# GpSimd normalises the output rows itself; the linear stage's normalisation in a three-operand form

## The chip, the cores and the metric

One core of a Trainium2 chip. The metric is the time of one execution on the device in microseconds (us). Five engines run their own queues and wait for each other by semaphores: TensorE (PE in the profile, its weight loads PEld), VectorE (DVE), ScalarE (ACT), GpSimd (POOL) and SyncE (SP), which here issues the DMAs.

## The reference

Sixteen sequences of 512 rows of 128 numbers pass a linear attention and then a two-layer local attention with a gated feed-forward part. Each of the two halves is wrapped alike: its input is layer-normalised, its output is layer-normalised, and the sum with the input goes on.

```python
x = x + _layernorm(_L0_attn_ref(_layernorm(x), Wq, Wk, Wv, Wo))
x = x + _layernorm(_L0_ffn_ref(_layernorm(x), wqkv, ..., w2, b2))

def _layernorm(x, axis=-1, eps=1e-05):
    m = jnp.mean(x, axis=axis, keepdims=True)
    v = jnp.var(x, axis=axis, keepdims=True)
    return (x - m) / jnp.sqrt(v + eps)
```

The second output normalisation, that of the feed-forward half, is what the kernel calls "out"; that of the linear half it calls "attn". All of this is in 32-bit floats at the places in question.

## The kernel before

**Tiles.** An item is one of the 16 sequences. Its 512 rows are four tiles of 128 rows: SBUF tensors such as x_fin are [128 partitions, 4 tiles, 128 columns]. An item passes four stages: linear, layer 0, layer 1 and out. Several items are under way at once: while item n is normalised for output, items n+1 and later are in the stages before.

**Order.** Nothing is scheduled at run time. Each step (a kind, a layer, a tile, an item) has a time in the table TIMES, to which STARTS adds that of its stage and item; order_of sorts each engine's steps by these times. Within an engine the steps run strictly in that order, and each waits for semaphores of what it needs. PSUM banks are dealt out by the same numbers (banks_of, on the tensor table alone).

**The output rows.** VectorE's add_ffn (L1256) of layer 1 writes x_fin. ln_out takes statistics (L1055, L1059, L1061); GpSimd's r_out raises variance + eps to the power -0.5 into ln_rstd_out (L1342); VectorE's norm_out subtracts the mean and multiplies (normed, L1072, four operations, in place); SP's bring fetches the kept input rows to x_back; GpSimd's add_out adds x_fin to x_back (L1358); SP's store writes the result to the device's memory. norm_out stood at 467281 in VectorE's table, add_out at 499926 in GpSimd's, some 33 us apart.

**The linear stage's rows.** norm_attn calls the same normed, from a PSUM bank to att_rows (y_cols in the trace); GpSimd's add_mid (L1352) adds them.

**Steps around them.** On VectorE and ScalarE each tile of each layer has: the squares of q and k (ScalarE, qk_rows L935), their sums per head (VectorE, qk_sum L1174, qk_ss L1176), a first guess of the reciprocal root (ScalarE, L943, L945), one step of refinement (VectorE, L1183 to L1189, to qk_rnorm), the rotation (VectorE L1200 and L1204, then GpSimd's sum L1391 and scaling L1394), the transposes (TensorE L745, copied by ScalarE to qk_cols, L863), the scores (TensorE L765, their maxima VectorE s_low L1216, their exponentials ScalarE probs L977, divided by GpSimd L1404), transposes of these (TensorE L779, ScalarE probs_t L863). In the linear stage TensorE's sums over earlier rows are L649 to L660, GpSimd divides by the denominators (L1382) and spreads q over slots (L1373), TensorE's scores are L677 and VectorE masks them (L1154). s_rden, x_att and the like are small results on VectorE between these.

## Time and profile before

| | |
|---|---|
| Time, median of 3 runs (lowest, highest) | 1743.78 us (1741.53, 1743.99) |
| The profiled execution's own time | 1742.44 us |
| Its span in the profile | 1740.5 us |
| TensorE busy | 1495.4 us, 86% |
| VectorE, ScalarE, GpSimd busy | 79%, 78%, 65% |
| Mean granted clock of TensorE | 0.955 of full speed |
| Instructions at L1072 on VectorE | 64 for x_fin, 64 for y_cols |

The span runs from the first to the last recorded instruction; the execution's own time has 1.9 us more around it. A share of busy time is a mean over the whole span. "Idle before" is the time an engine stood still in front of an instruction, with what ended the wait.

### The profile page before, as it was taken

To read this page: it belongs to the slowest core of one execution; us is meant where nothing else is said; L and a number is where in the kernel's file an instruction comes from. 1 tells how busy PE (TensorE), PEld (TensorE's weight loads), DVE (VectorE), ACT (ScalarE), POOL (GpSimd) and SP (SyncE) were. 2 spreads that over 40 slices of the span, in tenths; PEclk is the share of its full clock that TensorE was granted. 3 is DMA by queue.
4 is the path that set the end of the run, shared out by engine and by line. 5 is a ranking of instruction groups with operands and counts; after the bars stand their busy time and mean duration, and the time that the engine had idled before them with its cause. 6 is when DMAs were issued, how large, how long until landed. Compare 5 with 4: busy or idle time off the path is not lost.

```text
span 1740.5 us, 60691 instructions
## 1 busy us (share of the span) xinstructions
PE 1495.4 (86%) x23132; PEld 1084.6 (62%) x23132; DVE 1372.6 (79%) x3862; ACT 1361.7 (78%) x4375; POOL 1132.0 (65%) x1174
## 2 busy tenths in 40 slices
PE   4687889989899888989988898998899899998774
PEld 3364666667666666766666676666666676665652
DVE  4667878787888878898887889888787988878462
ACT  3366788887889788888978888897888888888672
POOL 2365767677676667767666776766667676667461
PEclk9699999999999999999999999999999999999996
DMA  3001011111111112111111111111111111111101
GB/s 117 23 15 29 21 26 41 30 48 27 41 26 27 47 30 53 27 41 27 26 48 35 48 27 41 27 28 46 36 48 27 47 22 31 35 36 41 44 23 37
DMA packets 93246, 62.95 MB, mean 36 GB/s; under 512 B 42868, under 2 KB 77856, under 8 KB 92960
## 3 DMA queue, kind: packets, MB, share of 16 engines
q1 hardware_dynamic: 92960, 59.09, 14.0%
q8 instruction: 186, 3.05, 0.7%
q14 instruction: 100, 0.82, 0.2%
HBM read 12.92 MB, written 8.39 MB: 12 GB/s over the span
## 4 chain that ended last, share of the span: by engine, by line
PE 48%; DVE 20%; ACT 17%; issue 9%; POOL 5%; DMA 0%; SPq 0%; POOLq 0%; ACTq 0%; DVEq 0%
PE bank L731 7%; PE bank L796 4%; PE bank L765 4%; ACT probs L977 4%; PE bank L828 3%; PE bank L807 3%; PE bank L779 3%; DVE qk_sum L1174 3%; PE bank L698 3%; DVE x_fin L1072 3%; PE bank L840 3%; DVE qk_tmp L1204 3%; DVE qk_rows L1200 3%; PE bank L745 3%; DVE s_low L1216 2%
## 5 line engine op out<-in xcount | busy, mean ns | idle before, releaser
L1391 POOL TENSOR_TENSOR qk_rows<-qk_rows,qk_tmp 128x512 f32<-128x512 f32 x256 | 325.4, 1271 | 114.5 <-DVE qk_tmp L1204 114.4
L977 ACT ACTIVATE probs<-bank,s_low 128x128 f32<-128x128 f32 x1024 | 359.9, 388 | 13.8 <-DVE s_low L1216 13.5
L1404 POOL TENSOR_TENSOR probs<-probs,s_rden 128x512 f32<-128x512 f32 x256 | 261.0, 1040 | 139.9 <-DVE s_rden L1225 139.8
L1394 POOL TENSOR_TENSOR qk_rows<-qk_rows,qk_rnorm 128x512 f32<-128x512 f32 x256 | 268.3, 1048 | 121.5 <-DVE qk_rnorm L1189 111.5
L731 PE MATMUL bank<-wqkv_sb,h_cols 128*128 128x512 f16 x1152 | 274.7, 385 | 21.6 <-ACT probs L977 10.5
L977 ACT ACTIVATION_READ_ACCUMULATOR probs<-bank,s_low 128x1 f32 x1024 | 234.7, 229 | 0.0
L731 PEld LDWEIGHTS bank<-wqkv_sb,h_cols 128*128 128x128 f16 x1152 | 105.1, 98 | 155.5 <-issue 30.9
L863 ACT ACTIVATE probs_t<-bank 128x512 f32<-128x512 f32 x256 | 138.8, 595 | 69.4 <-PE bank L779 69.1
L1216 DVE TENSOR_REDUCE s_low<-bank 128x4 f32<-128x512 f32 x256 | 164.0, 682 | 33.1 <-PE bank L765 32.8
L863 ACT ACTIVATE qk_cols<-bank 128x512 f32<-128x512 f32 x256 | 138.6, 595 | 50.5 <-PE bank L745 48.8
L1174 DVE TENSOR_REDUCE qk_sum<-qk_rows 128x16 f32<-128x1024 f32 x128 | 155.2, 1212 | 26.1 <-ACT qk_rows L935 24.3
L1204 DVE TENSOR_TENSOR qk_tmp<-bank,rope 128x512 f32<-128x512 f32 x256 | 174.0, 680 | 0.0
L1200 DVE TENSOR_TENSOR qk_rows<-bank,rope 128x512 f32<-128x512 f32 x256 | 173.4, 677 | 0.0
L807 PE MATMUL bank<-wo_sb,o_cols 128*128 128x128 f32 x1024 | 144.2, 284 | 14.5 <-ACT v_rows L955 10.1
L935 ACT ACTIVATE qk_rows<-bank 128x512 f32<-128x512 f32 x256 | 144.4, 611 | 12.6 <-PE bank L731 10.8
L807 PEld LDWEIGHTS bank<-wo_sb,o_cols 128*128 128x128 f32 x1024 | 127.0, 192 | 37.0 <-ACT v_rows L955 18.7
L765 PE MATMUL bank<-qk_cols 64*64 64x128 f32 x4096 | 145.5, 284 | 0.0
L796 PE MATMUL bank<-probs_t,v_even 128*64 128x64 f32 x2048 | 134.8, 230 | 12.4 <-ACT probs_t L863 12.3
L765 PEld LDWEIGHTS bank<-qk_cols 64*64 64x64 f32 x4096 | 132.1, 143 | 10.4 <-issue 2.6
L828 PE MATMUL bank<-h_cols,w_sb 128*128 128x512 f16 (+1 forms) x576 | 136.0, 386 | 1.5 <-ACT h_cols L863 0.7
L1154 DVE TENSOR_TENSOR room<-bank,const 128x256 f32<-128x256 f32 x256 | 90.7, 417 | 58.3 <-PE bank L677 57.9
L796 PEld LDWEIGHTS bank<-probs_t,v_even 128*64 128x64 f32 x2048 | 107.8, 139 | 34.6 <-issue 11.2
(154 smaller groups left out, 3417.2 us busy)
## 6 DMA issues: line engine op xcount, KB each, us to landing
v_even<-v_rows SPq DMA_DIRECT2D x224, 128.0 KB, 2.3
x_in<-in_L_attn_x SPq DMA_DIRECT2D x16, 256.0 KB, 2.9
kept_rows<-x_in SPq DMA_DIRECT2D x16, 256.0 KB, 3.2
h_rows<-x_att SPq DMA_DIRECT2D x32, 128.0 KB
x_back<-kept_rows SPq DMA_DIRECT2D x16, 256.0 KB, 3.1
out<-x_back SPq DMA_DIRECT2D x16, 256.0 KB, 2.6
h_rows<-x_att SPq DMA_DIRECT2D x32, 112.0 KB
hidden<-in_L_ffn_wqkv SPq DMA_DIRECT2D x1, 768.0 KB
```

The source lines that it names most:

```text
L731: mm = pe.matmul(to[:, :], h_cols[st.l][:, x_half, st.j * P:(st.j + 1) * P], wqkv_sb[:, st.l, w_half, w * INNER:(w + 1) * INNER], start=(n ...
L765: mm = pe.matmul(to[half][w * WIN:(w + 1) * WIN, c * P:(c + 1) * P], qk_cols[st.l][rows, c, q_at + w * WIN:q_at + (w + 1) * WIN], qk_cols[ ...
L796: mm = pe.matmul(to[half * DH:(half + 1) * DH, c * P + w * WIN:c * P + (w + 1) * WIN], values[l][:, a, head * DH:(head + 1) * DH], probs_t ...
L807: mm = pe.matmul(to[:, 0:D], o_cols[st.l][:, c * P:(c + 1) * P], wo_sb[:, st.l, c, :], start=(c == 0), stop=(c == PAIRS - 1))
L863: return act.activation(to, of, ACT.Copy)
L977: act.activation(probs[st.l][:, a, n, :], bank[b[half]][:, c * P:(c + 1) * P], ACT.Exp, bias=s_low[st.l][:, a, n:n + 1], accum_out=s_sum[s ...
L1174: dve.tensor_reduce(of[:, :, 0], heads64(squares), AX.X, ALU.add).then_inc(dve_ss.of(st), 1)
L1200: dve.tensor_tensor(heads64(qk_rows[l][:, a, w, :]), heads64(of), cos.unsqueeze(1).to_broadcast([P, HEADS, DH]), ALU.mult).then_inc(dve_ro ...
L1204: dve.tensor_tensor(qk_tmp[l][:, w, :].rearrange("p (h t c) -> p h t c", t=2, c=DH // 2), of.rearrange("p (h t c) -> p h t c", t=2, c=DH / ...
L1391: pool.tensor_tensor(rows(w), rows(w), qk_tmp[l][:, w, :], ALU.add).then_inc(pool_qk.of(st), 1)
L1394: pool.tensor_tensor(heads64(rows(w)), heads64(rows(w)), qk_rnorm[l][:, a, w * HEADS:(w + 1) * HEADS].unsqueeze(2).to_broadcast([P, HEADS, ...
L1404: pool.tensor_tensor(probs[l][:, a, mine, :], probs[l][:, a, mine, :], s_rden[l][:, a, mine].unsqueeze(2).to_broadcast([P, PAIRS, P]), ALU ...
```

## The change

norm_out leaves VectorE's table and its step is gone. GpSimd's add_out now waits for its own ln_rstd_out, does the four subtract-and-multiply operations on x_fin in place, waits for them (a new signal pool_fin), then for x_back, and adds. No other number of the tables changes. normed, now used for the linear stage's rows alone, computes the same with a three-operand instruction: the mean as a column scalar, the reciprocal root as a tensor that is broadcast along the row.

```diff
-        "norm_out": [[467281]],
...
-        dve_ln = {k: signal(f"dve_ln_{k}", n, 1, 4 + 4 + 1 + (1 if k in ln_nmr else 4)) for k, n in ln_kinds.items()}
+        dve_ln = {k: signal(f"dve_ln_{k}", n, 1, 4 + 4 + 1 + (1 if k in ln_nmr else 4 if k == "attn" else 0)) for k, n in ln_kinds.items()}
...
+        pool_fin = signal("pool_fin", 1, 1, NT)
...
                     for j in range(NT):
-                        dve.tensor_scalar(to(j), of(j), ln_mv[k][l][:, j, 0:1], ln_rstd[k][l][:, j:j + 1],
-                                          ALU.subtract, ALU.mult).then_inc(sig.of(st), 1)
+                        dve.scalar_tensor_tensor(out=to(j), in0=of(j), scalar=ln_mv[k][l][:, j, 0:1],
+                                                 in1=ln_rstd[k][l][:, j:j + 1].to_broadcast([P, D]),
+                                                 op0=ALU.subtract, op1=ALU.mult).then_inc(sig.of(st), 1)
...
-                def norm_out(st, b):
-
-                    normed(st, "out", lambda j: x_fin[:, j, :], lambda j: x_fin[:, j, :])
...
                 def add_out(st):
-                    pool.wait_ge(*dve_ln["out"].at(st))
+                    pool.wait_ge(*pool_rstd["out"].at(st))
+                    for j in range(NT):
+                        pool.tensor_scalar(x_fin[:, j, :], x_fin[:, j, :], ln_mv["out"][0][:, j, 0:1],
+                                           ln_rstd["out"][0][:, j:j + 1], ALU.subtract, ALU.mult).then_inc(pool_fin.of(st), 1)
+                    pool.wait_ge(*pool_fin.at(st))
                     pool.wait_ge(*x_brought.at(st))
```

VectorE's instructions around the output normalisation of an item, before (the one that the trace shows at 769 us; x_res is the feed-forward sum of layer 0 of a later item, qk_sum the sum of squares of another tile):

```order
L1230 TENSOR_TENSOR x_att<-x_res,bank 128x128
L1225 RECIPROCAL s_rden<-s_sum 128x8
L1256 SCALAR_TENSOR_TENSOR x_res<-bank,x_att 128x512
L1072 TENSOR_SCALAR x_fin<-x_fin,ln_mv_out,ln_rstd_out 128x128 x4
L1174 TENSOR_REDUCE qk_sum<-qk_rows 128x16
L1176 TENSOR_REDUCE qk_ss<-qk_sum 128x16
L1216 TENSOR_REDUCE s_low<-bank 128x4 x2
```

And in the changed kernel, at the same place:

```order
L1222 RECIPROCAL s_rden<-s_sum 128x8
L1253 SCALAR_TENSOR_TENSOR x_res<-bank,x_att 128x512
L1171 TENSOR_REDUCE qk_sum<-qk_rows 128x16
L1173 TENSOR_REDUCE qk_ss<-qk_sum 128x16
L1213 TENSOR_REDUCE s_low<-bank 128x4 x2
L1197 TENSOR_TENSOR qk_rows<-bank,rope 128x512
```

The four x_fin operations are gone from between x_res and qk_sum; lines from there on carry numbers that are 3 lower.

GpSimd's instructions around the sum of the same item (at 805 us in the trace), with the semaphores that each waits for, before:

```order
L1404 TENSOR_TENSOR probs<-probs,s_rden 128x512
L1382 TENSOR_TENSOR la_phi<-la_phi,la_rden 128x128 [waits dve_aden_0] x2
L1358 TENSOR_TENSOR x_back<-x_fin,x_back 128x512 [waits x_brought_0,dve_ln_out_0]
L1391 TENSOR_TENSOR qk_rows<-qk_rows,qk_tmp 128x512 [waits dve_rope_1]
L1394 TENSOR_TENSOR qk_rows<-qk_rows,qk_rnorm 128x512 [waits dve_rnorm_1,pool_qk_1]
```

And in the changed kernel:

```order
L1405 TENSOR_TENSOR probs<-probs,s_rden 128x512
L1383 TENSOR_TENSOR la_phi<-la_phi,la_rden 128x128 [waits dve_aden_0] x2
L1355 TENSOR_SCALAR x_fin<-x_fin,ln_mv_out,ln_rstd_out 128x128 [waits pool_rstd_out_0]
L1355 TENSOR_SCALAR x_fin<-x_fin,ln_mv_out,ln_rstd_out 128x128 x3
L1359 TENSOR_TENSOR x_back<-x_fin,x_back 128x512 [waits x_brought_0,pool_fin_0]
L1392 TENSOR_TENSOR qk_rows<-qk_rows,qk_tmp 128x512 [waits dve_rope_1]
L1395 TENSOR_TENSOR qk_rows<-qk_rows,qk_rnorm 128x512 [waits dve_rnorm_1,pool_qk_1]
```

The four operations stand directly in front of the sum x_back, some 36 us after the place that they had on VectorE, and ahead of the rotation's L1391 (now L1392) of another tile. TensorE's, ScalarE's and SP's instructions keep their order.

## Rows read from the trace of the kernel before

**Rows 1.** The page, busy time by engine and the chain that ended last

```profile
PE 1495.4 (86%) x23132; PEld 1084.6 (62%) x23132; DVE 1372.6 (79%) x3862; ACT 1361.7 (78%) x4375; POOL 1132.0 (65%) x1174
...
PE bank L731 7%; PE bank L796 4%; PE bank L765 4%; ACT probs L977 4%; PE bank L828 3%; PE bank L807 3%; PE bank L779 3%; DVE qk_sum L1174 3%; PE bank L698 3%; DVE x_fin L1072 3%; PE bank L840 3%; DVE qk_tmp L1204 3%; DVE qk_rows L1200 3%; P
```

**Rows 2.** Chain in order of time, whole span: start us, us, what

```profile
363.64 3.71 DVE x_fin L1072 x4
...
1570.61 3.71 DVE x_fin L1072 x4
```

**Rows 3.** Line 1072: count, duration ns min/median/max, first and last start

```profile
L1072 DVE TENSOR_SCALAR y_cols<-bank,ln_mv_attn,ln_rstd_attn x64: 399/402/411, 60.4 to 1537.3; 128x128 f32<-128x128 f32 x64
L1072 DVE TENSOR_SCALAR x_fin<-x_fin,ln_mv_out,ln_rstd_out x64: 336/1076/1427, 363.6 to 1736.1; 128x128 f32<-128x128 f32 x64
```

**Rows 4.** Timeline at 769 us: start, us, engine, line, what, [idle before]

```profile
769.22 1.09 ACT L935 ACTIVATE qk_rows<-bank 128x512 f32<-128x512 f32 x2
769.35 3.71 DVE L1072 TENSOR_SCALAR x_fin<-x_fin,ln_mv_out,ln_rstd_out 128x128 f32<-128x128 f32 x4
769.59 1.27 POOL L1391 TENSOR_TENSOR qk_rows<-qk_rows,qk_tmp 128x512 f32<-128x512 f32 x1
770.94 1.04 POOL L1394 TENSOR_TENSOR qk_rows<-qk_rows,qk_rnorm 128x512 f32<-128x512 f32 x1
772.03 0.46 PE L745 MATMUL bank<-const,qk_rows 64*128 64x64 f32 x8 [0.23 <-POOL qk_rows L1394]
772.98 1.21 DVE L1174 TENSOR_REDUCE qk_sum<-qk_rows 128x16 f32<-128x1024 f32 x1
774.81 1.06 ACT L863 ACTIVATE qk_cols<-bank 128x512 f32<-128x512 f32 x2
775.44 0.79 PE L649 MATMUL bank<-la_phi,const 128*128 128x128 f32 x2 [2.94 <-ACT qk_cols L863]
780.08 1.29 DVE L1216 TENSOR_REDUCE s_low<-bank 128x4 f32<-128x512 f32 x2 [0.52 <-PE bank L765]
```

**Rows 5.** Timeline of TensorE at 575 us

```profile
574.74 0.80 PE L649 MATMUL bank<-la_phi,const 128*128 128x128 f32 x2 [3.94 <-ACT qk_cols L863]
```

**Rows 6.** Windows: stretch, us, busy PE, PEld, DVE, ACT, POOL, granted clock, DMA share, GB/s

```profile
369.64:376.64 7.00, 6.32 (x97) 5.41 (x98) 6.86 (x17) 5.44 (x22) 3.04 (x4) 0.76 0.37 110
...
1576.61:1583.61 7.00, 6.06 (x90) 5.04 (x90) 6.23 (x12) 5.49 (x22) 3.31 (x3) 0.53 0.25 66
822.96:828.00 5.04, 3.81 (x126) 3.34 (x126) 4.77 (x14) 4.37 (x15) 4.18 (x5) 1.00 0.26 59
```

**Rows 7.** Timeline at 805 us, and last line 1185 as in rows 3

```profile
804.85 0.77 POOL L1382 TENSOR_TENSOR la_phi<-la_phi,la_rden 128x128 f32<-128x128 f32 x2
805.58 1.26 POOL L1358 TENSOR_TENSOR x_back<-x_fin,x_back 128x512 f32<-128x512 f32 x1
806.80 1.27 POOL L1391 TENSOR_TENSOR qk_rows<-qk_rows,qk_tmp 128x512 f32<-128x512 f32 x1
...
809.01 0.16 DVE L1183 TENSOR_TENSOR qk_step<-qk_guess 128x16 f32<-128x16 f32 x1
809.74 1.04 POOL L1394 TENSOR_TENSOR qk_rows<-qk_rows,qk_rnorm 128x512 f32<-128x512 f32 x1 [1.67 <-DVE qk_rnorm L1189]
818.81 2.10 PE L731 MATMUL bank<-wqkv_sb,h_cols 128*128 128x512 f16 x9 [0.23 <-DVE x_att L1230]
...
L1185 DVE SCALAR_TENSOR_TENSOR qk_step<-qk_step,qk_ss x128: 174/176/1199, 79.3 to 1681.1; 128x16 f32<-128x16 f32 x128
```

**Rows 8.** Groups by form: count, busy us, mean ns; last the timeline at 832 us

```profile
L1342 POOL TENSOR_TENSOR ln_rstd_ffn<-ln_rstd_ffn,minus_half 128x4 f32<-128x4 f32 x32 | 32.5, 1016 | 34.0 <-DVE ln_nmr_ffn L1064 34.0
L1245 DVE SCALAR_TENSOR_TENSOR hidden<-bank,b_cols,hidden 128x512 f32<-128x512 f32 x64 | 46.2, 742 | 20.8 <-ACT hidden L1010 15.5 <-PE bank L828 5.4
...
831.78 2.04 POOL L1404 TENSOR_TENSOR probs<-probs,s_rden 128x512 f32<-128x512 f32 x2
...
831.84 1.37 DVE L1072 TENSOR_SCALAR y_cols<-bank,ln_mv_attn,ln_rstd_attn 128x128 f32<-128x128 f32 x4 [0.73 <-POOL ln_rstd_attn L1342]
```

More of the change, by code:

```diff
@@ L221 @@
           "norm_mid")
-OUT = ("ln_out", "r_out", "norm_out", "bring", "add_out", "store")
+OUT = ("ln_out", "r_out", "bring", "add_out", "store")
 def stage_of(kind, l):
@@ L1263, in _ @@
                         "ln_ffn": (ln_ffn, None), "ln_out": (ln_out, None),
-                        "norm_out": (norm_out, None), "arope": (rope_linear, "aqkv"), "phi": (phi_linear, None),
+                        "arope": (rope_linear, "aqkv"), "phi": (phi_linear, None),
                         "den": (divide_linear, "at"), "mask": (mask_linear, "as"), "h": (lower_h, "h"),
```

## The prediction

> **What bounds the kernel now.** I read the page first. TensorE is busy 86% of the span, VectorE 79%, ScalarE 78%: none is full, so the order of the work and its waits set the time. The chain that ended last is spread over many lines, none above 7%; one of them is VectorE's x_fin L1072, with 3% [rows 1]. 3% is much for a step whose result nobody is in a hurry for, so I went after that line. In order of time the chain holds a piece "DVE x_fin L1072 x4" of 3.7 us once per batch item, 13 times, from 363.64 to 1570.61 [rows 2]; eleven are 3.71 us long, two 4.5 us. The line's own view shows why: the four operations take 336 ns at best and 1076 ns at the median, while the same operation on a PSUM input (y_cols) always takes 402 ns [rows 3]. Only the SBUF-to-SBUF form is stretched, and it is stretched where GpSimd works almost without a pause: from 769.59 and from 770.94 [rows 4]. So VectorE waits for GpSimd's instructions, not for data. GpSimd is not slowed by it: its 128x512 sum takes 1.27 us there as everywhere.
>
> Then, what waits behind it. In the item at 769 us, qk_sum (L1174) starts when x_fin is through, at 772.98, though its input, ScalarE's squares (L935), was complete at 769.22 + 1.09 = 770.31. ScalarE stands before its next qk_cols copy until 774.81, since a step that needs the sum is queued ahead of it. TensorE, through with L745 at 772.5, stands idle 2.94 us until L649 at 775.44 [rows 4]. The idle time is 2.94 us in ten of the 13 items, 3.94 in two [rows 5] and 3.52 in one. The last reading is the clock. In the 7 us behind that idle time the granted clock averages 0.76 to 0.78 in seven items and 0.51 to 0.59 in six; it is at 0.5, the 1.2 GHz level, for 3 to 6 us of them. In the stretch from 822.96, which begins with an idle time of 1.23 us (3.81 of its 5.04 us are busy), it stays at 1.00, which is 2.4 GHz [rows 6].
>
> **The change part by part.**
>
> VectorE loses x_fin. In the item at 769 us qk_sum can start at 770.35, when the squares are there: 2.63 us sooner, not 3.71. What is late next is GpSimd: its L1394 ends at 770.94 + 1.04 = 771.98, TensorE's second half of L745 follows at 772.03 and ends at 772.49, and only then can the qk_cols copy start, at 772.53 instead of 774.81 [rows 4]. That is 2.28 us, and it leaves TensorE idle 0.66 us instead of 2.94. With 3.28 us in the two items with 3.94 us of idle time and about 2.9 in the one with 3.52: 10 x 2.28 + 2 x 3.28 + 2.9 = **32 us**. The last three items have no stretched x_fin on the chain.
>
> The clock. With 0.66 us of idle time, less than the 1.23 us that cost nothing [rows 6], I take it that the clock stays up. The time given back is the lost share of the windows: seven items at about 0.765, 7 us x 0.235 = 1.6 us each, six at about 0.56, 3.1 us each, together 30 us; TensorE is busy 90% of these windows (6.32 of 7.00 [rows 6]), so 27 us. In those six items not all can be kept: VectorE itself gains only the 2.6 us and the 0.52 us that it idles at 780.08 [rows 4], 3.1 in all, where TensorE and ScalarE would gain over 4. Followed through its next instructions VectorE is about 0.5 us late at the masks (L1154): 6 x 0.5 = 3 us. Left: **24 us**.
>
> GpSimd gains four tensor_scalar operations and a wait for them in front of each sum at L1358. The trace shows no such operation on GpSimd. From below: free, 0. From above: its slowest short instruction, the power on 4 elements, 1016 ns each [rows 8], so 4.1 us. The nearest row is a product of the same 128x128 size, L1382: two in a row take 0.77 us together [rows 7], so they follow each other at some 0.37 us. I take that, so 1.5 us with 0.1 for the wait: 1.6 us. Queued behind on GpSimd is the sum of the rotated rows, L1391 at 806.80, which would end at 809.7 instead of 808.07. After it GpSimd idles 1.67 us until 809.74 for VectorE's qk_rnorm [rows 7], so its own queue just takes it. But VectorE's small operations at 809.01 read two SBUF inputs, and such a one (L1185) takes 176 ns at the median and 1199 at most [rows 7], when GpSimd is at work. They now meet L1391 and lose up to 0.5 us. TensorE waits for VectorE right after (0.23 us for x_att at 818.81 [rows 7]), so I count 0.3 us of it: 13 x 0.3 = **4 us lost**. If the cover of 1.67 us is gone, each further microsecond reaches TensorE through L1373 in the same queue. The store of the output stands on SP behind DMAs that a later part of the same item needs, and the next write of x_fin comes later still; neither becomes late.
>
> The last item is in the open: its normalisation ran on VectorE in 1.11 us between GpSimd's power and sum, and costs 1.6 on GpSimd, **0.3 to 0.5 us lost**.
>
> y_cols in the three-operand form: 402 ns before [rows 3]. The nearest row is a three-operand operation with a PSUM input of 512 columns, 742 ns [rows 8]; one of 128 columns should lie well under that, near the 402. Between 0.1 us saved and 0.34 lost each, four times per item. Behind it stands GpSimd's sum L1352, for which GpSimd is not free until 833.8, as it divides probs from 831.78 on, while y_cols ends at 831.84 + 1.37 = 833.2 [rows 8]: 0.6 us of cover. I take it at **nothing**, and at up to 0.9 us per item if every operation took 742 ns.
>
> A rule speaks against the change. Rows 3 and 4 show VectorE held up by GpSimd for 13 x 3.7 us. The Trainium skill, Perfetto Trace Analysis, Optimizing Scalar/DVE Operations, says that moving operations between VectorE and GpSimd may not help, as they share an SBUF read port. By that rule the wait would only change its place, and the time would be that of the third rival below. A price comes from GPSIMD Engine Reference, Engine selection: one-input operations run there at about line rate, which is an estimate of 0.11 us for 128 columns at its 1.2 GHz; by it the 4 us of loss would fall away and the sum would be 56 instead of 52.
>
> **Sum.** -32 - 24 + 4 + 0.4 = -52 us against the profiled execution (span 1740.5, its own time 1742.44): 1690. The median of the three runs, 1743.78, is 1.3 above it: **1692 us**.
>
> **The rivals.**
>
> 1. The idle time shrinks but the clock falls all the same, or waits behind it take what it gives (ScalarE is as full there as VectorE). For it: in seven items the clock came back within 4 us, so it reacts to small things; in the stretch from 785 us on TensorE has GpSimd's L1394 only 2 us ahead of it. Against: the 1.23 us row. Time: 1744 - 32 + 5, about 1717.
>
> 2. GpSimd's new operation costs what its power costs, 1 us. Then 4.2 us stand against 1.67 of cover, 2.5 us per item reach TensorE by L1373, 13 x 2.5 = 32: 1744 - 56 + 32 + 3, about 1722. For it: the power takes that with 4 elements per partition. Against: L1382, with 128.
>
> 3. The wait changes its place: GpSimd's longer queue holds VectorE's two-input operations and TensorE's L745 as x_fin was held, and 3.5 us or more per item come back. Time: within 3 us of 1744. Against: GpSimd is busy only 65% of the span [rows 1].
>
> 4. Slower. One mechanism: GpSimd's operation with two column scalars is far slower than any row shows. The point is where the delay per item passes 56 / 13 = 4.3 us, so 4.3 + 1.67 = 6 us for the four, 1.5 us each. At 2.5 us each the delay is 8.4 us, 109 us in all: about 1797. No row excludes it, as the trace shows no operation of this kind there.
>
> 5. The change does not do what it says, as x_fin was no true part of the chain and something else holds TensorE until 775 us. The squares and L1394 speak against it; it would look like rival 3.
>
> **How the numbers follow.** Forecast 0.50 (1680 to 1705), rival 1 0.18, rival 2 0.13, rivals 3 and 5 together 0.10, rival 4 0.09. The range has to reach over the forecast and rivals 1 and 2 to hold 8 in 10: down to 1680 (both losses nil, all of the clock) and up to 1725. A measurement of this kernel can tell about 0.2%, 3.5 us, from no change. Faster: 0.50 + 0.18 + 0.13 = 0.81; same 0.09; slower 0.10.
>
> **What would show it.** Right: qk_sum starts with ScalarE's squares, TensorE's wait before L649 is under 1 us, the clock in the windows of rows 6 is above 0.95, the x_fin rows stand on GpSimd with 0.3 to 0.45 us each. Clock step wrong: short wait, clock still at 0.5. GpSimd step wrong: x_fin rows near 1 us, and TensorE waiting at L677 for L1373's line. The whole is wrong if TensorE still idles near 3 us before L649.

## The result and the profile after

The changed kernel takes 1727.47 us (median of 3 runs, 1726.87 to 1732.27) against 1743.78: a ratio of 0.992, with a 95% interval from 0.9904 to 0.9936. It is faster by some 16 us. The forecast was 1692, with a range up to 1725, so the direction holds and the size does not. The profiled execution took 1727.47 us itself, its span is 1725.3 us (1740.5 before), and the mean granted clock of TensorE is 0.968 (0.955 before).

The page, busy time by engine and the chain that ended last by line, where x_fin stood with 3% before [rows 1]:

```profile
PE 1473.8 (85%) x23132; PEld 1063.4 (62%) x23132; DVE 1343.9 (78%) x3798; ACT 1366.6 (79%) x4375; POOL 1183.8 (69%) x1238
...
ACT probs L977 7%; PE bank L731 6%; PE bank L840 3%; DVE s_low L1213 3%; PE bank L796 3%; PE bank L698 3%; PE bank L745 3%; PE bank L765 3%; DVE qk_sum L1171 2%; DVE qk_tmp L1201 2%; DVE qk_rows L1197 2%; PE bank L807 2%; POOL probs L1405 2%; DVE qk_step L1182 2%; PE bank L677 2%
```

VectorE's x_fin is gone from the chain, and TensorE is busy 21.6 us less with the same matmuls: that is the clock. Line numbers have moved by up to three. The two changed operations, as in [rows 3] (count, duration in ns min/median/max, first and last start):

```profile
L1355 POOL TENSOR_SCALAR x_fin<-x_fin,ln_mv_out,ln_rstd_out x64: 791/797/804, 396.1 to 1720.5; 128x128 f32<-128x128 f32 x64
```

```profile
L1072 DVE SCALAR_TENSOR_TENSOR y_cols<-bank,ln_mv_attn,ln_rstd_attn x64: 341/343/352, 60.0 to 1518.6; 128x128 f32<-128x128 f32 x64
```

On GpSimd x_fin costs 797 ns an operation, with hardly any scatter, where the forecast had 370. y_cols is 59 ns an operation shorter.

The place of [rows 4] in the changed kernel, now at 766 us. The timeline (start, us, engine, line, what, idle time before):

```profile
765.88 0.46 PE L745 MATMUL bank<-const,qk_rows 64*128 64x64 f32 x8 [0.24 <-POOL qk_rows L1395]
...
766.43 1.08 ACT L863 ACTIVATE qk_cols<-bank 128x512 f32<-128x512 f32 x2 [0.32 <-PE bank L745]
...
767.09 0.49 PE L649 MATMUL bank<-la_phi,const 128*128 128x128 f32 x2 [0.74 <-ACT qk_cols L863]
```

The qk_cols copy now starts 0.55 us after the first of L745's matmuls, where it was 2.78 us after it. TensorE stands idle 0.74 us before L649 instead of 2.94, and it is 0.74 us in every one of the 15 items that wait here (three of them had 0.74 us before too). The wait of 3.52 us, which stood in front of L759, is now 1.32 us. The windows of 7 us behind L649's idle time, as in [rows 6] (stretch, us, busy PE, PEld, DVE, ACT, POOL, granted clock, DMA share, GB/s), first and last of the twelve from 367 us on:

```profile
366.99:373.99 7.00, 6.14 (x115) 4.95 (x116) 6.86 (x16) 6.78 (x25) 5.30 (x6) 1.00 0.51 138
...
1461.16:1468.16 7.00, 6.14 (x115) 4.95 (x116) 6.86 (x16) 6.95 (x25) 5.30 (x6) 1.00 0.53 131
```

The clock is 1.00 in all twelve, where it was 0.76 to 0.78 in seven and 0.51 to 0.59 in six. So both halves of the expected gain are there. What ate it stands in TensorE's groups (instructions, busy us and mean ns, idle time before with what ended it). First the kernel before:

```profile
L745 PE MATMUL bank<-const,qk_rows 64*128 64x64 f32 x2048 | 95.9, 229 | 26.6 <-POOL qk_rows L1394 15.6 <-issue 7.7 <-DVE qk_tmp L1204 3.0
L677 PE MATMUL bank<-room,la_qk_cols 32*64 32x256 f32 x1024 | 46.0, 414 | 10.4 <-ACT qk_cols L863 4.0 <-POOL room L1373 3.3 <-DVE h_cols L1165 2.1
L649 PE MATMUL bank<-la_phi,const 128*128 128x128 f32 x128 | 31.7, 333 | 41.3 <-ACT qk_cols L863 39.6 <-DVE la_phi L1127 1.7
```

and the changed one:

```profile
L745 PE MATMUL bank<-const,qk_rows 64*128 64x64 f32 x2048 | 96.9, 230 | 28.2 <-POOL qk_rows L1395 17.0 <-DVE qk_tmp L1201 6.9 <-issue 3.9
...
L677 PE MATMUL bank<-room,la_qk_cols 32*64 32x256 f32 x1024 | 47.4, 425 | 40.3 <-POOL room L1374 22.0 <-DVE h_cols L1162 15.0 <-ACT qk_cols L863 2.9
...
L649 PE MATMUL bank<-la_phi,const 128*128 128x128 f32 x128 | 28.8, 307 | 12.9 <-ACT qk_cols L863 11.2 <-DVE la_phi L1124 1.7
```

The account between the two spans: L649's wait for ScalarE's copy 39.6 to 11.2, **-28.4**; TensorE's busy time **-21.6**; L677's wait for GpSimd (room, L1374) 3.3 to 22.0, **+18.7**; L677's wait for VectorE's h_cols 2.1 to 15.0, **+12.9**; the last item, from the start of GpSimd's power to the end of its sum, 3.5 to 5.6, **+2.1**. Together -16.3 us, of a measured -15.2; other lines make up the rest, L745 with +1.6 among them (of its idle time more is put down to qk_tmp and as much less to issue). A gain of 50 us was made and 35 of it given back, almost all in front of one line.

The two new waits, first the one for GpSimd. Timeline at 796 us:

```profile
795.80 3.13 POOL L1355 TENSOR_SCALAR x_fin<-x_fin,ln_mv_out,ln_rstd_out 128x128 f32<-128x128 f32 x4
799.01 1.27 POOL L1359 TENSOR_TENSOR x_back<-x_fin,x_back 128x512 f32<-128x512 f32 x1
800.24 1.27 POOL L1392 TENSOR_TENSOR qk_rows<-qk_rows,qk_tmp 128x512 f32<-128x512 f32 x1
801.89 1.04 POOL L1395 TENSOR_TENSOR qk_rows<-qk_rows,qk_rnorm 128x512 f32<-128x512 f32 x1 [0.38 <-DVE qk_rnorm L1186]
...
805.25 1.04 POOL L1374 TENSOR_TENSOR room<-la_qk_cols,const 128x512 f32<-128x512 f32 x1
```

```profile
806.34 0.69 PE L677 MATMUL bank<-room,la_qk_cols 32*64 32x256 f32 x16 [1.49 <-POOL room L1374]
```

```profile
799.21 1.10 DVE L1180 TENSOR_TENSOR qk_step<-qk_guess 128x16 f32<-128x16 f32 x1
800.35 1.20 DVE L1182 SCALAR_TENSOR_TENSOR qk_step<-qk_step,qk_ss 128x16 f32<-128x16 f32 x1
```

Four operations and the wait for them take 3.2 us, the idle time that had stood behind the sum was 1.67 us [rows 7], and TensorE waits 1.49 us at the end of GpSimd's queue. Twelve items show this wait, with 1.46 to 1.89 us each. GpSimd still idles 0.38 us for qk_rnorm, as VectorE's small operations in front of it now stand beside GpSimd's sums and last 1.10 and 1.20 us. The other new wait stands 30 us earlier, and GpSimd's new operations are not near it:

```profile
771.07 2.04 POOL L1405 TENSOR_TENSOR probs<-probs,s_rden 128x512 f32<-128x512 f32 x2
...
772.17 0.97 DVE L1182 SCALAR_TENSOR_TENSOR qk_step<-qk_step,qk_ss 128x16 f32<-128x16 f32 x1
...
773.07 1.27 POOL L1392 TENSOR_TENSOR qk_rows<-qk_rows,qk_tmp 128x512 f32<-128x512 f32 x1
773.17 1.20 DVE L1186 SCALAR_TENSOR_TENSOR qk_rnorm<-qk_step,qk_guess 128x16 f32<-128x16 f32 x1
...
775.33 0.69 DVE L1162 TENSOR_TENSOR h_cols<-bank,h_cols 64x511 f16<-64x511 f32 x1
...
776.12 0.69 PE L677 MATMUL bank<-room,la_qk_cols 32*64 32x256 f32 x16 [1.05 <-DVE h_cols L1162]
```

VectorE's L1182, a product of 16 columns, ends at 773.14, 0.03 us after GpSimd's L1405 (773.11); L1186 ends at 774.37, 0.03 us after L1392 (774.34). So even the smallest of VectorE's operations with two SBUF inputs stand still until the GpSimd instruction beside them is through. Behind them h_cols is late, and TensorE, which now comes here earlier, waits 1.01 to 1.14 us for it in each of 14 items. Counted from the start of L649, TensorE stands ready for L677 after 8.0 us, where it came after 10.5 before; h_cols is complete after 8.9 us, where it was after 9.5.

### The profile page after: what moved, and what is told of

Same layout as the page of the kernel before. It is cut to its first block, busy times and chain, and to the rows that moved or that the text cites. A ratio compares the mean times of both kernels' runs of the same rounds, so it can differ in the third digit from the quotient of the medians.

```text
span 1725.3 us, 60692 instructions
## 1 busy us (share of the span) xinstructions
PE 1473.8 (85%) x23132; PEld 1063.4 (62%) x23132; DVE 1343.9 (78%) x3798; ACT 1366.6 (79%) x4375; POOL 1183.8 (69%) x1238
## 4 chain that ended last, share of the span: by engine, by line
PE 38%; DVE 22%; ACT 19%; issue 11%; POOL 8%; DMA 1%; SPq 1%; POOLq 0%; ACTq 0%; DVEq 0%
ACT probs L977 7%; PE bank L731 6%; PE bank L840 3%; DVE s_low L1213 3%; PE bank L796 3%; PE bank L698 3%; PE bank L745 3%; PE bank L765 3%; DVE qk_sum L1171 2%; DVE qk_tmp L1201 2%; DVE qk_rows L1197 2%; PE bank L807 2%; POOL probs L1405 2%; DVE qk_step L1182 2%; PE bank L677 2%
## 5 line engine op out<-in xcount | busy, mean ns | idle before, releaser
L1392 POOL TENSOR_TENSOR qk_rows<-qk_rows,qk_tmp 128x512 f32<-128x512 f32 x256 | 325.7, 1272 | 113.6 <-DVE qk_tmp L1201 113.5
L1405 POOL TENSOR_TENSOR probs<-probs,s_rden 128x512 f32<-128x512 f32 x256 | 261.3, 1042 | 138.3 <-DVE s_rden L1222 138.0
L1395 POOL TENSOR_TENSOR qk_rows<-qk_rows,qk_rnorm 128x512 f32<-128x512 f32 x256 | 268.7, 1050 | 100.8 <-DVE qk_rnorm L1186 90.7
L731 PE MATMUL bank<-wqkv_sb,h_cols 128*128 128x512 f16 x1152 | 275.7, 386 | 22.4 <-ACT probs L977 10.6
L731 PEld LDWEIGHTS bank<-wqkv_sb,h_cols 128*128 128x128 f16 x1152 | 105.3, 99 | 157.4 <-issue 32.8
L935 ACT ACTIVATE qk_rows<-bank 128x512 f32<-128x512 f32 x256 | 144.7, 611 | 12.9 <-PE bank L731 11.1
L807 PEld LDWEIGHTS bank<-wo_sb,o_cols 128*128 128x128 f32 x1024 | 130.1, 196 | 36.3 <-ACT v_rows L955 18.7
L796 PE MATMUL bank<-probs_t,v_even 128*64 128x64 f32 x2048 | 133.4, 229 | 11.1 <-DMA v_even<-v_rows 5.2
L765 PE MATMUL bank<-qk_cols 64*64 64x128 f32 x4096 | 134.8, 270 | 0.0
L796 PE MATMUL bank<-probs_t,v_rows 128*64 128x64 f32 x2048 | 128.2, 223 | 0.0
L765 PEld LDWEIGHTS bank<-qk_cols 64*64 64x64 f32 x4096 | 122.0, 134 | 8.9 <-issue 0.2
```

The lines of the kernel that those rows point to most:

```text
L731: mm = pe.matmul(to[:, :], h_cols[st.l][:, x_half, st.j * P:(st.j + 1) * P], wqkv_sb[:, st.l, w_half, w * INNER:(w + 1) * INNER], start=(n ...
L765: mm = pe.matmul(to[half][w * WIN:(w + 1) * WIN, c * P:(c + 1) * P], qk_cols[st.l][rows, c, q_at + w * WIN:q_at + (w + 1) * WIN], qk_cols[ ...
L796: mm = pe.matmul(to[half * DH:(half + 1) * DH, c * P + w * WIN:c * P + (w + 1) * WIN], values[l][:, a, head * DH:(head + 1) * DH], probs_t ...
L807: mm = pe.matmul(to[:, 0:D], o_cols[st.l][:, c * P:(c + 1) * P], wo_sb[:, st.l, c, :], start=(c == 0), stop=(c == PAIRS - 1))
L1392: pool.tensor_tensor(rows(w), rows(w), qk_tmp[l][:, w, :], ALU.add).then_inc(pool_qk.of(st), 1)
L1395: pool.tensor_tensor(heads64(rows(w)), heads64(rows(w)), qk_rnorm[l][:, a, w * HEADS:(w + 1) * HEADS].unsqueeze(2).to_broadcast([P, HEADS, ...
```

## The experiments

Three questions: is the gain on record real once GpSimd's new work is left out; does the length of that piece, or its place, or the work itself cost the rest; and is the wait for h_cols a loss of its own. Each figure below is a median, with its lowest and highest run; ratios are to the kernel before in the same series (its medians there are 1741.8 to 1743.6). The changed kernel's 1727.47 stands beside a before of 1743.78, so a difference to it can be up to 2 us off.

**1. No normalisation on GpSimd.** The changed kernel without the four operations and their wait.

```diff
-                    for j in range(NT):
-                        pool.tensor_scalar(x_fin[:, j, :], x_fin[:, j, :], ln_mv["out"][0][:, j, 0:1],
-                                           ln_rstd["out"][0][:, j:j + 1], ALU.subtract, ALU.mult).then_inc(pool_fin.of(st), 1)
-                    pool.wait_ge(*pool_fin.at(st))
```

> The changed kernel without the four operations on x_fin: the output rows are left unnormalised, so this run shows what the time would be if they cost GpSimd nothing. Theory A (they are too long for the place: 0.80 us each, 3.13 us against 1.67 us of cover, and they hold VectorE's two-input operations besides): the waits of TensorE for L1374's room and for L745 go back to what they were, 2.3 us in each of 13 items, about 1698. Rival B (the gain of the front part is lost because VectorE is late at h_cols, whatever GpSimd does behind): within 5 us of the changed kernel's 1727.5. Rival C (the idle time in front of L649 was never worth what I counted): also near 1727.

Measured: 1698.70 us (1693.91 to 1699.80), ratio 0.9756, 0.974 to 0.9772. GpSimd's piece costs 28.8 us, where the forecast had 4. TensorE's wait for GpSimd at L677 is back to what it was, and the wait for h_cols stands unchanged (line numbers are one lower here):

```profile
L676 PE MATMUL bank<-room,la_qk_cols 32*64 32x256 f32 x1024 | 46.1, 415 | 22.5 <-DVE h_cols L1161 14.9 <-ACT qk_cols L862 3.9 <-POOL room L1369 3.3
```

This is the most that taking x_fin off VectorE can bring without another edit, 43 us (1741.8 to 1698.7). The forecast had 56 for it. The missing 13 us have the size of this row's 14.9 less 2.1, which is an argument until run 8. The time is theory A's, but not its terms: it had 2.3 us of waiting in each of 13 items, and the wait at this line falls by 18.7 us. The two profiles lie 33.6 us apart, as run 1's profiled execution was its fastest. TensorE's idle time is 22.5 of it (17.8 in front of L677, 3.8 in front of L796), its busy time 7.9 and the last item 3.3.

**2. Two large operations in place of four small ones.** The subtraction and the product as one 128x512 tensor_tensor each, the column broadcast along the row; same place in the queue.

```diff
-                    for j in range(NT):
-                        pool.tensor_scalar(x_fin[:, j, :], x_fin[:, j, :], ln_mv["out"][0][:, j, 0:1],
-                                           ln_rstd["out"][0][:, j:j + 1], ALU.subtract, ALU.mult).then_inc(pool_fin.of(st), 1)
+                    pool.tensor_tensor(x_fin[:, :, :], x_fin[:, :, :], ln_mv["out"][0][:, :, 0:1].to_broadcast([P, NT, D]),
+                                       ALU.subtract).then_inc(pool_fin.of(st), 1)
+                    pool.wait_ge(*pool_fin.at(st, 1))
+                    pool.tensor_tensor(x_fin[:, :, :], x_fin[:, :, :], ln_rstd["out"][0][:, :].unsqueeze(2).to_broadcast(
+                        [P, NT, D]), ALU.mult).then_inc(pool_fin.of(st), 1)
```

> The same work at the same place on GpSimd in two operations of 128x512 with a broadcast operand (about 1.04 us each, as the row of L1404 has it) and two waits of 0.08: 2.2 us in place of 3.2. Theory A: 1 us less in each of 13 items, about 13 us under the changed kernel, 1714. Rival B: no difference beyond 3 us. If the number of instructions counts and not their sum: the same 13 us or more.

Measured: 1707.79 us (1705.99 to 1708.36), ratio 0.9805, 0.979 to 0.9819. The two operations take 1.04 us each. The wait for GpSimd at L677 is 9.9 us where the changed kernel has 22.0:

```profile
L677 PE MATMUL bank<-room,la_qk_cols 32*64 32x256 f32 x1024 | 45.8, 411 | 28.9 <-DVE h_cols L1162 15.0 <-POOL room L1376 9.9 <-ACT qk_cols L863 3.6
```

One microsecond less per item on GpSimd gives 20 us, where theory A had 13. This wait accounts for 12 of it, TensorE's idle time in front of L796 (11.1 to 7.3) for 3.8 and the last item for 1; TensorE's busy time is the same.

**3. The piece twice.** The four operations a second time in front, into a tile that nobody reads.

```diff
+                    for j in range(NT):
+                        pool.tensor_scalar(room2[:, j, :], x_fin[:, j, :], ln_mv["out"][0][:, j, 0:1],
+                                           ln_rstd["out"][0][:, j:j + 1], ALU.subtract, ALU.mult)
```

> The changed kernel with a second set of the four operations, to a spare tile, in front of the first: GpSimd's piece is 6.3 us. Theory A: each microsecond beyond the cover reaches TensorE, 3.1 us in each of 13 items, 40 us over the changed kernel, about 1768, slower than before. Rival B: under 10 us over it.

Measured: 1788.92 us (1786.48 to 1790.35), ratio 1.0271, 1.0254 to 1.0287: 61 us more than the changed kernel, not 40. The wait, 55.3 us at L678 against 22.0, gives 33 of the 40 us expected. The rest is the clock, which falls behind each of the long waits. First and last of twelve, then the windows:

```profile
407.97 1.16 PE L678 MATMUL bank<-room,la_qk_cols 32*64 32x256 f32 x16 [4.38 <-POOL room L1378]
```

```profile
1549.10 1.16 PE L678 MATMUL bank<-room,la_qk_cols 32*64 32x256 f32 x16 [4.29 <-POOL room L1378]
```

```profile
407.97:414.97 7.00, 6.39 (x62) 3.91 (x62) 4.41 (x14) 4.05 (x19) 5.82 (x7) 0.60 0.06 13
...
1549.10:1556.10 7.00, 6.39 (x59) 3.84 (x60) 4.28 (x13) 3.87 (x18) 4.69 (x5) 0.50 0.06 13
```

TensorE is busy 1503.0 us here, 29.2 more than in the changed kernel; 33.3 of waiting and 29.2 of clock make 62.5, against 58.7 between the spans. Eight operations of 0.79 us are as long as four of 1.6, just beyond the 1.5 from which the fourth rival lets the change end slower, and slower it is. By that rival's own sum (1744 - 56 + 13 x 4.6) it would end 4 us above the kernel before; it ends 47 above, as that sum has neither the 29 us of clock nor the 12.9 us for h_cols.

**4. The piece at another place.** The same four operations, as a step of their own 12.7 us ahead of the sum (772.69 against 785.36), where GpSimd was idle for 3.4 us.

```diff
+        "fin": [[483600]],
...
-                def add_out(st):
+                def norm_fin(st):
                     pool.wait_ge(*pool_rstd["out"].at(st))
...
+
+                def add_out(st):
                     pool.wait_ge(*pool_fin.at(st))
```

> The four operations moved on GpSimd's own queue to where it idles 3.41 us, between probs and the rotation's L1392 of layer 1 (from 783.1 to 786.5 us in the profile of the changed kernel), the sum stays where it is. Theory A: they are free there, so this comes within 3 us of the run without them, about 1699. If their length is paid wherever they stand, because GpSimd is full over the period: near 1727. If they hold VectorE there as well (its mask and sum rows have one SBUF input, so they should not): between the two.

Measured: 1706.08 us (1704.34 to 1709.02), ratio 0.9798, 0.9781 to 0.9815. The instructions are the same as in the changed kernel, their place alone gives 21 us:

```profile
772.69 3.12 POOL L1356 TENSOR_SCALAR x_fin<-x_fin,ln_mv_out,ln_rstd_out 128x128 f32<-128x128 f32 x4
776.13 1.27 POOL L1395 TENSOR_TENSOR qk_rows<-qk_rows,qk_tmp 128x512 f32<-128x512 f32 x1 [0.32 <-DVE qk_tmp L1202]
```

The piece fills the idle time but for 0.32 us. Seven microseconds against run 1 stay, more than the 3 that were expected. Of these 3.2 are the last item, where the four operations stand in the open. What the other four are is not shown: the two profiles lie 11.3 us apart, not seven, and 6.4 of that is TensorE's busy time (1472.3 against 1465.9).

**5. VectorE keeps the work, at another place.** The kernel before, one number changed.

```diff
-        "norm_out": [[467281]],
+        "norm_out": [[489700]],
```

> The kernel before, with one number changed: VectorE keeps the four operations on the output rows (x_fin), but they stand about 22 us later in its order, between the masks of one item and the sums of squares of another, where the trace of the changed kernel has GpSimd idle for 3.4 us in nine of eleven middle items. Theory A (what cost time was that the four operations stood in front of qk_sum while GpSimd worked, not that they were VectorE's): they take near 0.34 us each in most items, TensorE's idle time in front of L650 falls to 0.7 us as in the changed kernel, the 1.4 us on VectorE cost up to 1 us per item later: 1700 to 1712 us. Theory B (VectorE has too much work here, and only another engine's taking it helps): the wait comes back at another line and the time is above 1725.

Measured: 1715.72 us (1713.62 to 1718.19), ratio 0.9848, 0.9833 to 0.9863. Without touching the engine, this beats the changed kernel by 12 us. What had cost time was that x_fin stood beside GpSimd's work and in front of qk_sum. The line, and TensorE in front of L649:

```profile
L1072 DVE TENSOR_SCALAR x_fin<-x_fin,ln_mv_out,ln_rstd_out x64: 298/340/1303, 382.6 to 1710.0; 128x128 f32<-128x128 f32 x64
```

```profile
L649 PE MATMUL bank<-la_phi,const 128*128 128x128 f32 x128 | 29.8, 316 | 16.7 <-ACT qk_cols L863 11.2 <-DVE qk_tmp L1204 3.3 <-DVE la_phi L1127 2.2
```

The median operation takes 340 ns instead of 1076, and the wait for the copy is 11.2 us as in the changed kernel. It is 3.7 us above the upper end of what theory A had: some of these operations are still stretched (up to 1303 ns), TensorE's wait for h_cols at L677 is 15.0 us here too, and new waits for qk_tmp stand at L649 (3.3 us) and L731 (5.5 against 3.2). It falls clearly under theory B's 1725. This place together with run 8's edit was not run, so how near VectorE's own version could come to the fastest one is open.

**6. y_cols alone.** The kernel before with the three-operand form for the linear stage's rows.

```diff
-                        dve.tensor_scalar(to(j), of(j), ln_mv[k][l][:, j, 0:1], ln_rstd[k][l][:, j:j + 1],
-                                          ALU.subtract, ALU.mult).then_inc(sig.of(st), 1)
+                        if k == "out":
...
+                            continue
+                        dve.scalar_tensor_tensor(out=to(j), in0=of(j), scalar=ln_mv[k][l][:, j, 0:1],
+                                                 in1=ln_rstd[k][l][:, j:j + 1].to_broadcast([P, D]),
+                                                 op0=ALU.subtract, op1=ALU.mult).then_inc(sig.of(st), 1)
```

> The kernel before, with the three-operand form in the linear stage's normalisation (y_cols) alone. Theory A: 343 ns instead of 402 ns an operation on VectorE, 0.24 us per item under 0.6 us of cover, so no change: 1740 to 1746 us. Rival: part of the gain of the whole change is this one's, since y_cols stands ahead of a copy that ScalarE and then TensorE wait for: 0.24 us in each of 16 items, 4 us, 1738 us.

Measured: 1742.71 us (1739.59 to 1743.72), ratio 0.9996, 0.9986 to 1.0005: no difference that can be measured, as the forecast had it.

**7. Both repairs.** Run 2's two operations at run 4's place.

> Both repairs in one: GpSimd normalises the output rows with two 128x512 operations of 1.04 us (2.1 us together instead of 3.1) and does it 27 us ahead of the sum, where its queue has 3.4 us of idle time. Theory A (the changed kernel lost 29 us to the length of GpSimd's piece in front of the rotated rows): the piece lies whole inside the idle time with over 1 us to spare, and the time is within 4 us of the kernel without any normalisation of these rows: 1695 to 1703 us. Rival (it is the work itself that costs, by the port that VectorE and GpSimd share): as the kernel with the early place alone, 1706, or above.

Measured: 1702.33 us (1699.88 to 1704.59), ratio 0.9775, 0.9758 to 0.9791. (The piece starts 12.7 us ahead of the sum, from 774.11 to 786.79, not 27 as the expectation has it.) This is 3.6 us above run 1, which does not normalise at all, and 25 below the changed kernel. The wait for GpSimd at L678 is 3.9 us, as before the change. The work itself costs next to nothing there, and of the 3.6 us the last item, where it stands in the open, takes 2.2; the wait for h_cols has the size that it has in the changed kernel:

```profile
L678 PE MATMUL bank<-room,la_qk_cols 32*64 32x256 f32 x1024 | 46.2, 414 | 23.0 <-DVE h_cols L1163 15.0 <-POOL room L1379 3.9 <-ACT qk_cols L864 3.7
```

**8. Both repairs, and h_cols first.** VectorE's two sums into h_cols ahead of the three small operations and la_phi, once per item.

```diff
-        "h": [[127486], [278620]],
+        "h": [[127486], [275000]],
```

> The kernel with both repairs, and VectorE's two sums into h_cols (of the second layer) put in front of its three small operations qk_step, qk_step, qk_rnorm and of la_phi, once per item. Theory A (what the forecast left out is that TensorE waits 1.05 us per item in front of the masks' products for h_cols, 15.0 us in all against 2.1 before): that wait goes, and the time falls by 8 to 13 us against the kernel with both repairs. Rival (the small operations are as urgent, since GpSimd's rotated rows wait for qk_rnorm): the wait moves to TensorE's products that wait for GpSimd's qk_rows, and the time is within 3 us of that kernel, or longer.

Measured: 1689.62 us (1687.52 to 1692.22), ratio 0.9698, 0.9683 to 0.9714: 12.7 us less than run 7, for one number. This is the fastest version. The wait for h_cols is gone:

```profile
L678 PE MATMUL bank<-room,la_qk_cols 32*64 32x256 f32 x1024 | 46.0, 414 | 9.0 <-ACT qk_cols L864 3.8 <-POOL room L1379 3.8 <-ACT probs_t L864 0.6
```

and the timeline shows that the rival's loss does not come about:

```profile
756.85 1.04 POOL L1410 TENSOR_TENSOR probs<-probs,s_rden 128x512 f32<-128x512 f32 x1
757.29 0.68 DVE L1161 TENSOR_TENSOR h_cols<-bank,h_cols 64x512 f16<-64x512 f32 x1 [0.46 <-ACT h_cols L864]
...
759.19 0.17 DVE L1183 SCALAR_TENSOR_TENSOR qk_step<-qk_step,qk_ss 128x16 f32<-128x16 f32 x1
759.39 0.17 DVE L1187 SCALAR_TENSOR_TENSOR qk_rnorm<-qk_step,qk_guess 128x16 f32<-128x16 f32 x1
```

h_cols reads PSUM and one SBUF tile and takes 0.68 us beside GpSimd as elsewhere. The two small operations shown, done behind it, fall into a gap between GpSimd's instructions and take 0.17 us each instead of 0.97 and 1.20. VectorE is busy 1299.6 us, 20.7 less than in run 7, with the same instructions.

**9. What the operation costs.** Run 2's kernel with a row of further GpSimd operations behind the last sum, where VectorE and TensorE are through.

> The changed kernel with the two 128x512 operations in place of the four, and behind the last sum of the last item, where VectorE and TensorE have nothing left to do, a row of further GpSimd operations on a spare tile, in groups: four each of 128x128 with two column scalars, with one column scalar, with two constants, with one constant, a difference with a broadcast column, a difference of two tiles; then single ones of 128x512. Theory A (the 0.80 us are the instruction's own, and come with the column scalars): the first group takes 0.8 us each with nothing beside it, the constants well under that, the differences near 0.37 us. Rival (0.80 us come from VectorE's work beside it): all groups lie at 0.45 us or less here. The kernel's time is about that of the kernel with two operations plus the row, 1707 plus some 15 us.

Measured, start and duration of each group:

```profile
1701.96 3.12 POOL L1367 TENSOR_SCALAR trial<-x_fin,ln_mv_out,ln_rstd_out 128x128 f32<-128x128 f32 x4
1705.18 2.34 POOL L1370 TENSOR_SCALAR trial<-x_fin,ln_mv_out 128x128 f32<-128x128 f32 x4
1707.61 2.48 POOL L1373 TENSOR_SCALAR trial<-x_fin 128x128 f32<-128x128 f32 x4
1710.17 2.01 POOL L1376 TENSOR_SCALAR trial<-x_fin 128x128 f32<-128x128 f32 x4
1712.27 1.47 POOL L1379 TENSOR_TENSOR trial<-x_fin,ln_mv_out 128x128 f32<-128x128 f32 x4
1713.81 1.47 POOL L1382 TENSOR_TENSOR trial<-x_fin 128x128 f32<-128x128 f32 x4
1715.40 2.07 POOL L1384 TENSOR_SCALAR trial<-x_fin,ln_mv_out,ln_rstd_out 128x512 f32<-128x512 f32 x1
...
1721.22 1.04 POOL L1390 TENSOR_TENSOR trial<-x_fin 128x512 f32<-128x512 f32 x1
```

Four in a row with two column scalars take 3.12 us with nothing beside them, so the price is the instruction's own and not contention. One column scalar: 0.58 us each. Two constants (L1373): 0.62, one constant (L1376): 0.50. A tensor_tensor, with a broadcast column or with a full second tile: 0.37, exactly the value of L1382 in [rows 7]. Theory A is half right: the 0.80 us are the instruction's own, but they don't come with the column scalars alone, as the constants are not cheap either. It is the whole tensor_scalar form. The kernel took 1724.70 us in one run, 17 more than run 2; the row itself is 20.3 us long.

**10. The changed kernel with h_cols first**, and **11. the kernel before with h_cols first**: run 8's number alone, in each.

> The changed kernel, with nothing else altered than the place of VectorE's two sums into h_cols (second layer), once per item: in front of qk_step, qk_step, qk_rnorm and la_phi instead of behind them. Theory A (TensorE's wait of 1.05 us per item for h_cols is a loss of its own, apart from the length of GpSimd's piece): the time falls by 10 to 13 us, to 1714 to 1718. Rival (in this kernel GpSimd's piece decides, and what TensorE gains in front of L677 it waits longer for GpSimd at the next place): within 4 us of 1727.

> The kernel before, with only VectorE's two sums into h_cols (second layer) moved in front of its three small operations and la_phi. In this kernel TensorE waits just 2.1 us in all for h_cols. Theory A (the wait came up only because TensorE arrives at L677 earlier once the 2.9 us are gone): nothing to gain here, 1739 to 1746 us. Rival (the order of these operations was a fault in the kernel before too): 1732 us or less.

Measured for run 10: 1719.23 us (1716.90 to 1719.60), ratio 0.9856, 0.9838 to 0.9873, so 8.2 us less than the changed kernel, a little short of theory A's 10 to 13. The wait for h_cols is gone and the one for GpSimd is untouched:

```profile
L677 PE MATMUL bank<-room,la_qk_cols 32*64 32x256 f32 x1024 | 47.6, 427 | 23.7 <-POOL room L1374 22.1 <-ACT probs_t L863 0.6 <-ACT qk_cols L863 0.5
```

What is missing is the clock. TensorE idles 20.1 us less than in the changed kernel and is busy 11.5 us more (1485.3 against 1473.8). Behind the wait for GpSimd at L677, 1.46 to 1.92 us in twelve items as there, the granted clock now averages 0.76 in all twelve windows of 7 us, where it did in three. One of them:

```profile
899.76:906.76 7.00, 6.40 (x67) 4.18 (x67) 5.69 (x17) 4.53 (x20) 6.19 (x7) 0.76 0.09 19
```

Why it falls here in every item is not shown.

Run 11: 1739.32 us (1735.81 to 1743.52), ratio 0.9978, 0.9965 to 0.999: within theory A's range, though the interval excludes that nothing is gained, 4.3 us below its kernel before. The same edit is worth 4 us in the kernel before, 8 in the changed one and 13 once GpSimd's piece is out of the way.

## Why the forecast was wrong in size

**The mechanism was right.** That x_fin stood beside GpSimd's work and held up qk_sum, ScalarE's copy and TensorE is what the trace after shows and what runs 1 and 5 confirm. Rivals 3 and 5 are out: the wait did not come back as it was. But the two new waits together are some 2.6 us in twelve items, against the third rival's 3.5 or more, and VectorE's two-input operations are held as it says.

**The 32 us of waiting** became 30.6: 28.4 in front of L649, in twelve items, since 0.74 us of idle time stayed instead of 0.66, and 2.2 in front of L759, where the thirteenth item's 3.52 us became 1.32 and 2.9 were counted. **The clock** stays at 1.00 behind 0.74 us of idle time, as taken from the 1.23 us row; TensorE's busy time fell by 21.6 us where 24 were counted. The half of rival 1 that lets the clock fall all the same is out. Its other half, that waits behind take what the first one gives, came true at h_cols.

**The step that failed: GpSimd's price.** The forecast chose 0.37 us for the new operation, from the 128x128 product at L1382, inside bounds of 0 and 1016 ns, because the size was the same. The operation measured 0.80 us. The row was right for its kind, a tensor_tensor; the form decides, and the new one is a tensor_scalar (run 9). Its sentence that each microsecond beyond the cover of 1.67 us reaches TensorE through L1373's queue gives 3.2 - 1.67 = 1.5 us with the measured duration, and 1.46 to 1.89 stand in the trace. That this fits so well is luck, as two things left out of it cancel. The forecast let VectorE's small operations lose up to 0.5 us beside GpSimd; at 799 us they last 1.10 and 1.20 us instead of about 0.17, so GpSimd still idles 0.38 us for them in front of L1395, uses only 1.29 us of the cover and falls behind by 1.9 us. And TensorE had some 0.45 us to spare in front of L677.

In time this term was 4 us lost by the forecast and 28.8 by run 1. The waits for GpSimd at L677 are 18.7 of it and the last item 3.3; the remainder is shared between L796 and TensorE's busy time, which the clock raises by 1.7 us behind each of the three waits where it falls to 0.76. The second rival, at 1722, came nearest, but not by its own terms: with 0.8 us in place of its 1 it would give about 1711, and h_cols, which it doesn't have, makes up the difference. The Trainium skill, GPSIMD Engine Reference, Engine selection, has one-input operations at about line rate; the trace disagrees, with 0.50 us for 128 columns in the cheapest case of run 9 and 0.80 here, against the estimate of 0.11 worked out from it.

**The second term that was too small: VectorE's lateness.** The forecast let VectorE be 0.5 us late in six items at the masks (L1154), 3 us. It is late at h_cols, one step earlier in its queue, by 1.05 us, in 14 items: 12.9 us more waiting than before, and 12.7 us come back when h_cols goes first (runs 7 and 8). The follow-up of VectorE's queue took its small operations as they stood before; in the kernel before they are held by GpSimd too (up to 1199 ns at L1185 [rows 7]), but TensorE came later and had to wait for them only twice. That it comes 2.5 us earlier now was not set against them.

**The sum with the measured sizes.** The forecast's 1692 us, plus 14.7 (18.7 at L677 for GpSimd instead of 4), plus 12.9 (h_cols), plus 1.7 (2.1 in the last item instead of 0.4), is 1721. The waiting and the clock, 1.4 and 2.4 us short, bring it to 1725, and small waits at other lines are what remains to 1727.47. That lies 2.5 us above the range, as it took both losses in one: the range's upper end was made by one rival at a time.

**y_cols** at nothing was right: 343 ns instead of 402, and run 6 measures no change.

**The rule that speaks against the change** (the Trainium skill, Perfetto Trace Analysis, Optimizing Scalar/DVE Operations: moving work between VectorE and GpSimd may not help) is half borne out. The move did help, by 16 us and in its best form by 40 (run 7), and the plain change of place on VectorE by 27 (run 5). What the traces show is finer. VectorE's tensor_scalar on an SBUF tile and its 16-column operations with both inputs in SBUF stand until a GpSimd instruction ends; those with a PSUM input (y_cols, h_cols) and the sum qk_sum over an SBUF tile, 1161 to 1222 ns, do not. Where VectorE's operation with two SBUF inputs starts first, GpSimd waits instead, which the prediction's "GpSimd is not slowed by it" leaves out. In the kernel before, at 31 us:

```profile
30.96 1.70 DVE L1286 SCALAR_TENSOR_TENSOR wqkv_sb<-hidden,wqkv_sb 128x1536 f16<-128x1536 f32 x1
31.12 1.80 POOL L1382 TENSOR_TENSOR la_phi<-la_phi,la_rden 128x128 f32<-128x128 f32 x1 [0.26 <-DVE la_rden L1147]
```

GpSimd's product, 0.41 us at the median, takes 1.80 us here and ends 0.26 us after VectorE's operation. In the middle of the kernel little of this shows: GpSimd's L1394 beside VectorE's L1127 takes 1.09 us instead of 1.04.

## What to carry to other kernels

Before work is moved to another engine, look whether it hurts only where it stands: one number in the order gave 27 us here, the move as made gave 16, and the move at a good place and in a cheap form 40. Price a moved operation by the form of the instruction as well as by its size, and where no row shows the form, let the range carry the upper bound through the queue behind it together with the other losses. When a wait is removed, ask of each engine that TensorE meets next how much slack it had there; here the wait for h_cols was worth 13 us once GpSimd's piece was short and early, half as much as the mistake in the price.

## What the runs showed of the hardware

- GpSimd on 128x128 in 32 bits: tensor_scalar 0.50 to 0.80 us by the number and kind of its scalars, tensor_tensor 0.37 us, whether the second input is a full tile or a broadcast column. On 128x512 the two-scalar form takes 2.07 us and tensor_tensor 1.04, so two tensor_tensor operations on 512 columns (2.1 us) beat four tensor_scalar operations on 128 (3.12).
- VectorE's 16-column operations with two SBUF inputs take 0.17 us, or as long as the GpSimd instruction beside them lasts, up to 1.2 us; they end 0.03 us after it. Their order relative to such an instruction was worth 20.7 us of VectorE's busy time (run 8), and 21.1 in run 11, where the time fell by only 4 us.
- The other way round, a GpSimd operation that starts 0.16 us after VectorE's with two SBUF inputs took 1.80 us instead of 0.41.
- The three-operand form on VectorE with a PSUM input and a broadcast second input is 59 ns faster on 128x128 than the form with two column scalars.
- TensorE's granted clock in the 7 us behind an idle time: 1.00 behind 0.74 us (twelve of twelve), 1.00 or 0.76 behind 1.5 to 1.9 us (nine and three of twelve in the changed kernel, none and twelve in run 10, so the idle time alone does not decide it), 0.50 to 0.76 behind 4.3 us (twelve of twelve, run 3). Behind 2.94 us it was 0.51 to 0.78. A long wait can so cost nearly as much again in clock: in run 3, 33 us of waiting brought 29 us of longer busy time.
